# First layers and attention of a three-layer network in one block on one core

## Chip, cores and metric

The kernel runs on one core of a Trainium2 chip. The metric is the device time of one execution in microseconds (us). The kernel before took 893.43 us in the median of 3 runs (891.24 to 893.94).

Engines: TensorE (PE; PEld is its weight load), VectorE (DVE), ScalarE (ACT), GpSimd (POOL) and SyncE (SP, which here only issues DMAs). Each engine takes its instructions in the order in which they are written, and semaphores connect the engines.

## The reference

There are 16 sequences of 256 tokens with 256 features. Each goes through three layers and a rotation; nothing crosses from one sequence to another. All is fp32.

```python
# layer 0, layer norm over a whole sequence, scale and shift from a small network on t
out = silu(scale * layer_norm(x, gamma, beta) + shift)
out = out @ W_in + b_in
out = silu(scale * layer_norm(out, gamma, beta) + shift)
x = out @ W_out + b_out + x
# layer 1, one of three small networks by condition[b] in {0, 1, 2}; "sr" has three products
x = token_norm(x + network_of[condition](x)) * gamma + beta
# layer 2
x = ln(x) * (1 + scale) + shift                          # "x3" in the kernel
scores = q @ k.T / 4 + attention_bias                    # 16 heads of 16
scores = where(src_mask, -inf, scores)
x = x + (softmax(scores) @ v) @ Wo + bo
x = x + gelu2((ln(x) * g2 + beta2) @ W1 + b1) @ W2 + b2  # 256 -> 1024 -> 256
# layer 3 rotates pairs of features by theta and phi
```

The attention bias is 16 x 16 x 256 x 256 fp32, 64 MB in all; it is by far the largest input.

## The kernel before

The program has four blocks, one after the other, with a barrier of all engines between them: `conditioning` (weights, scale and shift, to about 35 us), `first_layers` (layers 0 and 1 and the first norm of layer 2), `attention`, and `feed_forward`. Behind the first two blocks the barrier also clears the block's semaphores (`cleanup_on_exit`). The on-chip memory (SBUF) of one block is given back when it ends: the tiles of `attention` lie where those of `first_layers` were. x3, the result of `first_layers`, stays in memory for all 16 sequences.

**First layers.** Four lanes work on four sequences at a time, in four turns. The work of one sequence is cut into 41 stages, and the list `SLOT` gives each a slot. A lane starts 11 slots after the one before it, a turn is 44 slots long, and `run_stages` (L420) writes each engine's instructions in this order, for the middle turns in a hardware loop. The stages that matter here:

- X_IN: PE transposes x, DVE takes the statistics, and POOL computes xb = x + b_out (L770, 128x512).
- NORM0_U, NORM0_V (DVE, L695 and L701): the two passes of the normalisation; POOL computes the reciprocal root (L759) between them. L701 reads two tiles from SBUF. NORM1_U and NORM1_V are the same for the second norm.
- Y (ACT, L599) writes y from the product with W_in, Y_STATS (DVE, L666) takes its statistics.
- X1, X1_T: the sum with xb; POOL adds the next bias (L780).
- HIDDEN_MM, GELU, HIDDEN2_MM, GELU2, OUT1: the network chosen by `condition`; OUT1's product is L524.
- SUM (DVE, L715), token norms (L643, L637, L741), X3 (POOL, L791 and L794): z times the root plus the shift gives x3.
- NEXT_ADA loads the lane's next scale and shift. SP loads a lane's next x as soon as the x before it has been read.

Each lane has two of the eight banks of PE's accumulator memory (PSUM) and own tiles xb, f, v, y, x2, z, xs, x1, ada.

**Attention.** The work is cut into bursts of 8 heads by 128 queries: four bursts to a sequence, 64 in all. A burst has four units of two heads. Each burst needs its bias, 1 MB, in one of four buffers. SP loads a buffer again when the burst that used it has been scored. The steps of a burst:

- mask (POOL, L1283): adds the mask (0 or -2^100) to the burst's bias, two instructions of 128x1024.
- scores (PE, L1002): 12 matmuls, from q and from the keys set apart by head (`k_apart`).
- bias (DVE, L1193): adds the masked bias to the scores and takes the row minimum. Then exp (ACT, L1100), turn (PE, L1013), copies (ACT L1107, DVE L1201), apply (PE, L1030), the way back and the norm.

Per sequence come the transposes of x (PE, L954), projections to q, k and v with three matmuls to each product (L379 to L381), their splitting in two parts (ACT, DVE), the key separation on POOL (L1268, four instructions; the first two serve the first two bursts), x3 + bo on POOL (L1274), mask bits (L1259) and, every second sequence, the splitting of an eighth of the feed-forward weights on POOL (L1289, L1291). The order is written out by hand: `UNIT_AT`, `BURST_AT` and `BATCH_AT` give each step a tick relative to its unit, burst or sequence (8 ticks to a unit, 32 to a burst, 128 to a sequence), and every engine's instructions are written by going through the ticks. The first sequence's projections are written ahead of all ticks.

`mask_bias`, the step that the change cuts up, before:

```python
pool.wait_ge(bias_in[y % BURSTS], 16 * (b + 1))
for half in range(2):
    part = bias[:, y % BURSTS, half * BU:(half + 1) * BU, :]
    last = pool.tensor_tensor(part, part, mask_sum[b % LANES][:, c:c + 1, :].to_broadcast([P, BU, S]), ALU.add)
last.then_inc(bias_masked, 1)
```

**Feed-forward.** Two lanes, eight pairs of sequences; the change gives its tiles other places in memory and nothing else.

## Time and profile before

| | |
|---|---|
| Median of 3 runs | 893.43 us |
| The profiled execution's own time | 895.5 us |
| Its span, first to last instruction | 893.8 us |
| Mean granted PE clock | 0.944 of full |
| PE busy | 785.0 us, 88% |
| DVE busy | 658.4 us, 74% |
| ACT busy | 580.7 us, 65% |
| POOL busy | 631.1 us, 71% |
| First layers | about 35.6 to 266.8 us |
| Attention | about 267.9 to 685.1 us |
| Feed-forward | about 685.4 us to the end |

The span is the time from the first to the last instruction in the trace; the time of the execution has 1.7 us around it. Busy shares over the whole span mix stages with different limits, so the rows below are taken by stage. A wait is named by what ended it; "issue" means that the profile shows nothing that ended it. Matmuls are pipelined, so that a busy PE is not a PE at its peak.

### The profile page before, as it was taken

The page shows a single profiled execution, that of the slowest core. Times are in us where ns is not written, and L with a number is a line of the kernel's source. Part 1 is how long each engine was busy: PE and PEld are TensorE (multiplying, and loading weights), DVE is VectorE, ACT ScalarE, POOL GpSimd, SP SyncE. Part 2 cuts the span into 40 slices and gives each one's busy share as a digit, 9 for nine tenths or more (in the row PEclk, how much of TensorE's full clock was granted, in tenths as well). Part 3 has the DMA queues.
Part 4 walks back from the last instruction along what each step waited for, and adds up shares of the span by engine and source line. Part 5 has one row for each costly group of instructions (what it writes and reads, how often), then busy time and mean ns, then how long its engine had stood idle before and what let it go on. Part 6 is the DMA issues. An engine that isn't in the chain of part 4 may idle for free. (4 is left out here: it accounts for less than half of the span.)

```text
span 893.8 us, 21736 instructions
## 1 busy us (share of the span) xinstructions
PE 785.0 (88%) x7349; PEld 679.8 (76%) x7350; DVE 658.4 (74%) x2217; ACT 580.7 (65%) x1250; POOL 631.1 (71%) x527
## 2 busy tenths in 40 slices
PE   3679779778846999999999999999995999999996
PEld 1657668666735787887888788878773999999996
DVE  4367997998763898997999899989974555555541
ACT  2035556555613888887888788889873766666662
POOL 1133665666557999999999999999981255665563
PEclk9589999989986999999999999999998899999999
DMA  7600111100007556555665555565510000000000
GB/s 275 222 23 26 42 43 35 47 17 21 25 1 231 169 192 192 158 190 160 191 205 177 173 180 181 183 203 156 183 59 1 1 23 23 23 23 23 23 24 24
DMA packets 90001, 92.75 MB, mean 104 GB/s; under 512 B 7532, under 2 KB 85268, under 8 KB 89780
## 3 DMA queue, kind: packets, MB, share of 16 engines
q1 hardware_dynamic: 87860, 87.36, 31.0%
q10 hardware_dynamic: 1728, 3.15, 1.1%
q8 instruction: 53, 0.87, 0.4%
q0 software_dynamic: 320, 1.05, 0.3%
q14 instruction: 40, 0.33, 0.1%
HBM read 87.32 MB, written 4.23 MB: 102 GB/s over the span
## 5 line engine op out<-in xcount | busy, mean ns | idle before, releaser
L1283 POOL TENSOR_TENSOR b_bias<-b_bias,b_mask_sum 128x1024 f32<-128x1024 f32 x128 | 302.0, 2394 | 5.5 <-DMA b_bias<-in_fside_Bx16xSxS 4.2
L1100 ACT ACTIVATE b_prob<-b_prob,b_lowest 128x256 f32<-128x256 f32 x512 | 227.9, 504 | 20.4 <-DVE b_lowest L1193 19.5
L1193 DVE CUSTOM_DVE_ANT_0 b_prob<-ps,b_bias 128x256 f32<-128x256 f32 x512 | 193.3, 419 | 34.0 <-PE ps L1002 24.5
L1013 PE MATMUL ps<-ident,b_prob 128*128 128x128 f32 x1024 | 143.0, 281 | 3.4 <-ACT b_prob L1100 2.2
L1013 PEld LDWEIGHTS ps<-ident,b_prob 128*128 128x128 f32 x1024 | 115.4, 143 | 18.6 <-issue 9.2
L1201 DVE COPY b_pT<-ps 128x512 f32<-128x512 f32 x128 | 87.5, 683 | 2.1 <-PE ps L1013 1.6
L1107 ACT ACTIVATE b_pT<-ps 128x512 f32<-128x512 f32 x128 | 75.7, 591 | 18.5 <-PE ps L1013 18.5
L1002 PE MATMUL ps<-b_k_apart,b_q 32*128 32x512 f32 x768 | 63.7, 433 | 15.4 <-issue 9.5
L379 PE MATMUL ps<-c_h_part,w_ff 128*128 128x256 f32 x256 | 74.2, 290 | 0.8 <-DVE c_h_part L1449 0.8
L380 PE MATMUL ps<-c_h_part,w_ff 128*128 128x256 f32 x256 | 73.5, 287 | 0.0
L381 PE MATMUL ps<-c_h_part,w_ff 128*128 128x256 f32 x256 | 73.4, 287 | 0.0
L379 PE MATMUL ps<-w_ff,c_act_part 128*128 128x256 f32 x256 | 73.0, 285 | 0.0
L381 PE MATMUL ps<-w_ff,c_act_part 128*128 128x256 f32 x256 | 72.5, 283 | 0.0
L380 PE MATMUL ps<-w_ff,c_act_part 128*128 128x256 f32 x256 | 72.4, 283 | 0.0
L1030 PE MATMUL ps<-b_pT,b_v 128*32 128x128 f32 x2048 | 69.3, 276 | 1.4 <-DVE b_ctx L1217 1.1
L1459 DVE TENSOR_TENSOR c_act_part<-c_act,c_act_part 128x512 fp32r<-128x512 f32 x64 | 47.3, 740 | 30.6 <-ACT c_act_part L1420 29.3
L1030 PEld LDWEIGHTS ps<-b_pT,b_v 128*32 128x32 f32 x2048 | 52.1, 110 | 12.8 <-issue 8.6
L1489 POOL TENSOR_TENSOR x<-x,rows 128x512 f32 (+1 forms) x16 | 23.6, 1473 | 52.5 <-DVE c_norm L1442 52.5
L1403 ACT ACTIVATE c_h<-ps,vecs 128x256 f32<-128x256 f32 x32 | 16.3, 560 | 67.3 <-PE ps L1372 67.3
L578 ACT ACTIVATE a_f<-a_v,shift,scale 128x256 f32<-128x256 f32 x64 | 34.9, 593 | 38.6 <-DVE a_v L701 38.4
L759 POOL TENSOR_TENSOR a_st<-a_st,halves 128x1 f32<-128x1 f32 x32 | 24.5, 767 | 44.6 <-DVE a_st L692 44.6
L1002 PEld LDWEIGHTS ps<-b_k_apart,b_q 32*128 32x128 f32 x768 | 33.0, 187 | 29.0 <-issue 24.9
(200 smaller groups left out, 2135.9 us busy)
## 6 DMA issues: line engine op xcount, KB each, us to landing
b_bias<-in_fside_Bx16xSxS SPq DMA_DIRECT2D x64, 1024.0 KB, 5.3
x_lane<-in_x SPq DMA_DIRECT2D x16, 256.0 KB, 2.7
out<-c_rot SPq DMA_DIRECT2D x16, 256.0 KB, 2.1
a_ada<-ada_scratch ACTq DMA_DIRECT2D x12, 256.0 KB, 3.1
b_ff_raw<-in_ff SPq DMA_DIRECT2D x8, 256.0 KB, 5.3
rows<-in_rows SPq DMA_DIRECT2D x1, 1152.0 KB, 12.3
p_w<-in_L_cond_W SPq DMA_DIRECT2D x1, 1024.0 KB, 9.4
w_sr_w<-in_sr_w SPq DMA_DIRECT2D x2, 512.0 KB, 7.9
```

The lines of the kernel that those rows point to most:

```text
L379: pe.matmul(out, lhs[0], rhs[0], start=first, stop=False)
L380: pe.matmul(out, lhs[0], rhs[1], start=False, stop=False)
L381: return pe.matmul(out, lhs[1], rhs[0], start=False, stop=last)
L1002: last = pe.matmul(ps[:, S_BANK + e, :], q_part[l][row:row + 2 * HD, qh, m, c * P:(c + 1) * P], k_apart[l][row:row + 2 * HD, m, kh, :, :]. ...
L1013: last = pe.transpose(ps[:, T_BANK + x % 2, j * P:(j + 1) * P], prob[:, x % NP_, j * P:(j + 1) * P], t["ident"][:, :])
L1030: last = pe.matmul(ps[h * VT:(h + 1) * VT, V_BANK, g * P:(g + 1) * P], v_tile[b % LANES][:, kc, m * BH + head, :], pT[:, (BU * y + head // ...
L1100: act.activation(prob[:, r, j * S:(j + 1) * S], prob[:, r, j * S:(j + 1) * S], ACT.Exp, bias=lowest[:, r, j:j + 1], scale=-1.0).then_inc(e ...
L1107: act.activation(pT[:, x % NPT, :, :].rearrange("p j q -> p (j q)"), ps[:, T_BANK + x % 2, :], ACT.Copy).then_inc(copied[x % 2], 1)
L1193: dve.tensor_tensor_reduce(prob[:, r, j * S:(j + 1) * S], ps[:, S_BANK + e, j * S:(j + 1) * S], bias[:, y % BURSTS, 2 * e + j, :], -1.0, 3 ...
L1201: dve.tensor_copy(pT[:, x % NPT, :, :].rearrange("p j q -> p (j q)"), ps[:, T_BANK + x % 2, :]).then_inc(copied[x % 2], 1)
L1283: last = pool.tensor_tensor(part, part, mask_sum[b % LANES][:, c:c + 1, :].to_broadcast([P, BU, S]), ALU.add)
L1459: dve.tensor_tensor(a_part[l][:, 1, 2 * j:2 * j + 2, :], act_[l][:, 2 * j:2 * j + 2, :], a_part[l][:, 0, 2 * j:2 * j + 2, :].bitcast(F32), ...
```

## The change

- `first_layers` and `attention` no longer have blocks of their own: each returns functions that write an engine's instructions of one tick, and `first_and_attention` goes through one common series of ticks for both. A slot of the first layers is 7 ticks; the attention's tick 0 is tick 1526 of the series. At the same tick the attention's steps are written first. There is no barrier and no clearing of semaphores between the two; the clearing now stands between attention and feed-forward.
- The loop of the first layers is written out in full. `MOVED` shifts 43 single stages of sequences 10 to 15 by -34 to +35 ticks.
- Sequence 0's projections, keys and mask bits get ticks of their own (`FIRST_AT`), from -815 to -18: its x is transposed at -274, its scores come at -34 as before. The last lane's last x3 (sequence 15) stands at tick 21 of the attention's count, its last product at -91.
- SP issues the loads of the masks and of the first three bursts' bias at the start, ahead of the x loads of the second turn. These three bursts are masked in quarters (128x512 each), twelve instructions, at the ticks `EARLY_MASK_AT`. The fourth buffer is loaded when lane 0 has finished.
- Memory is shared by hand (`Place`): the open region (x and key parts, q of even sequences, probabilities, masks, three bias buffers) lies beside the first layers; other attention tiles lie where lanes were, and their first writers wait for the x3 of that lane's last sequence (`lane_done`). PSUM banks are renumbered, and their first users wait for the lane's last sum or last Gelu.
- To make room, a lane's x2 and xs use xb's memory and z uses y's. So xb = x + b_out moves from slot 0 to slot 14 (stage X_BIAS), and Y waits for x3 of the lane's sequence before.
- SP's load of a lane's next x still waits for xb, which now comes at slot 14.

```diff
+SLOT_TICKS = 7
+ATTENTION_AT = 1526
+EARLY_MASK_AT = (-812, -770, -690, -622, -544, -502, -436, -396, -356, -316, -302, -276)
+MOVED = {
+    (15, 10): -7, (35, 10): 4, (36, 10): -3, (7, 11): -3, (15, 11): -14, (17, 11): 7, (34, 11): 6, (40, 11): 3,
...
+    (37, 15): 7, (38, 15): 7, (41, 15): 35,
+}
...
 SLOT = (0, 1, 1, 2, 2, 3, 5, 7, 7, 10, 14, 14, 14, 15, 17, 18, 18, 19, 20, 20, 22, 24, 26, 28, 30, 33, 36,
-        37, 40, 43, 44, 45, 49, 51, 51, 52, 53, 54, 55, 56, 63)
+        37, 40, 43, 44, 45, 49, 51, 51, 52, 53, 54, 55, 56, 63, 14)
...
+class Place:
+    def __init__(self, nc, at, size):
+        self.nc, self.at, self.end = nc, at, at + size
+
+    def tile(self, name, shape, dt=F32):
+        made = self.nc.alloc_sbuf_tensor_at(name, shape, dt, offset=self.at)
+        self.at += -(-int(np.prod(shape[1:])) * (1 if dt == U8 else 4) // 32) * 32
+        assert self.at <= self.end, name
+        return made
...
+LANE = 7 * 2048 + 288
+OPEN = 28 * 2048 + 1184
...
-            with nc.cleanup_on_exit():
-                first_layers(nc, a, t, ps, ada)
-        with ExitStack() as ctx:
-            t["ff"] = sb("w_ff", [P, 2, DC * FF + FC * D], F32R, ctx)
-            attention(nc, a, t, ps)
-            feed_forward(nc, a, t, ps, out)
...
+        lane_at = [lanes_at + LANE * ((l + 1) % LANES_A) for l in range(LANES_A)]
+        lanes = [Place(nc, at, LANE) for at in lane_at]
+        places = [Place(nc, lane_at[0], LANE), Place(nc, lane_at[1], 2 * LANE),
+                  Place(nc, once_at, lanes_at + LANE - once_at)]
+        open_place = Place(nc, once_at - OPEN, OPEN)
+        t["ff"] = places[-1].tile("w_ff", [P, 2, DC * FF + FC * D], F32R)
+        ff_end = places[-1].at
+        with nc.cleanup_on_exit():
+            first_and_attention(nc, a, t, ps, ada, lanes, places, open_place)
+        feed_forward(nc, a, t, ps, out, [Place(nc, once_at - OPEN, OPEN),
+                                         Place(nc, ff_end, lanes_at + LANES_A * LANE - ff_end)])
...
-def by_route(eng, route, body):
-
+def by_route(eng, cond, b, body, neither=None):
+
+    route = eng.value_load(cond[0:1, b:b + 1])
...
+def first_and_attention(nc, a, t, ps, ada, lanes, places, open_place):
+
+    one = first_layers(nc, a, t, ps, ada, lanes)
+    two = attention(nc, a, t, ps, places, open_place, one)
+    ticks = range(ATTENTION_AT + two.ticks)
+
+    block = nc.Block()
+    with block:
+        @block.sync
+        def _(sp):
+            one.early(sp)
+            two.early(sp)
+            one.sync(sp)
+            two.sync(sp)
+
+        @block.tensor
+        def _(pe):
+            stages, pieces = one.tensor(pe), two.tensor(pe)
+            for k in ticks:
+                pieces(k - ATTENTION_AT)
+                stages(k)
...
-    def run_stages(eng, stage):
-
-        apart = TURN_SLOTS // LANES_A
...
-        with eng.Fori(0, TURNS - ahead) as i:
-            for k in range(first, first + TURN_SLOTS):
-                slot(k, i, range(ahead + 1))
...
+    places = {}
+    for turn in range(TURNS):
+        for l in range(LANES_A):
+            for s_, slot in enumerate(SLOT):
+                at = SLOT_TICKS * (TURN_SLOTS * turn + TURN_SLOTS // LANES_A * l + slot)
+                places.setdefault(at + MOVED.get((s_, LANES_A * turn + l), 0), []).append((at, l, s_, turn))
+
+    def in_order(stage):
+
+        def at(tick):
+            for _at, l, s_, turn in sorted(places.get(tick, ())):
+                stage(s_, turn, l)
+        return at
...
-        x2 = per_lane("a_x2", [P, TC, D])
-        z = per_lane("a_z", [P, TC, D])
-        xs = per_lane("a_xs", [P, TC, D])
...
+    z = [tile[:, :, :] for tile in y]
+    x2 = xs = xb
...
+            elif st_ == Y:
+                act.wait_ge(s["y_mm"], n)
+                if i:
+                    act.wait_ge(s["x3"], n - LANES_A)
...
+    EARLY = BURSTS - 1
+    X_BANK, S_BANK, T_BANK, V_BANK = 0, 1, 5, 7
+    LAST = B - LANES_A
...
+    def lane_done(eng, l):
+
+        eng.wait_ge(before.x3, LAST + l + 1)
...
+    def early(sp):
+        sp.dma_start(head_rows[:, :], a["head_rows"]).then_inc(once_in, 16)
+        for b in range(LANES):
+            load_mask(sp, b)
+        for y in range(BURSTS - 1):
+            load_bias(sp, y)
+
+    def sync(sp):
+        lane_done(sp, 0)
+        load_bias(sp, BURSTS - 1)
...
+        def turn_x(b):
+            pe.wait_ge(before.x3, b + 1)
+            if b == 0:
+                pe.wait_ge(before.summed[0], TURNS)
...
+            if y:
+                pe.wait_ge(scored, 2 * BU * y)
+            else:
+                pe.wait_ge(before.summed[1], TURNS)
+                pe.wait_ge(before.hidden[2], TURNS)
...
+        def turn(x):
+            pe.wait_ge(exped, 2 * (x + 1))
+            if x >= 2:
+                pe.wait_ge(copied[x % 2], x // 2)
+            if x == 0:
+                pe.wait_ge(before.summed[2], TURNS)
+            if x == 1:
+                pe.wait_ge(before.hidden[3], TURNS)
...
+        def copy_turned(x):
+            act.wait_ge(turned, x + 1)
+            if x < NPT:
+                lane_done(act, LANES_A - 2)
...
+        def mask_part(y, piece, of):
+            b, _m, c = burst_of(y)
+            n = BH // of
+            if piece == 0:
                 pool.wait_ge(q["mask"], b + 1)
                 pool.wait_ge(bias_in[y % BURSTS], 16 * (b + 1))
...
+            part = bias[y % BURSTS][:, piece * n:(piece + 1) * n, :]
+            done = pool.tensor_tensor(part, part, mask_sum[b % LANES][:, c:c + 1, :].to_broadcast([P, n, S]), ALU.add)
+            if piece == of - 1:
+                done.then_inc(bias_masked, 1)
...
+            for y in bursts(k, "mask"):
+                if y >= EARLY:
                     mask_bias(y)
...
+            for n, early in enumerate(EARLY_MASK_AT):
+                if k == early:
+                    mask_part(n // 4, n % 4, 4)
...
+FIRST_AT = {
+    "x_mm": -274, "x_hi": -287, "x_lo": -276, "q_mm": -253, "q_hi": -255, "q_lo": -229, "k_mm": -224, "k_hi": -228,
+    "k_lo": -186, "v_mm": -108, "v_in": -72, "keys": -99, "bo": -92, "ones": -18, "mask_bits": -815,
+}
```

The functions for the other engines and stages are the same instructions as before, indented anew.

## Rows read from the trace of the kernel before

**Rows 1.** Busy us by stage: PE, PEld, DVE, ACT, POOL, then granted clock, DMA share, GB/s.

```profile
80.00:240.00 160.00, 134.79 (x612) 111.08 (x610) 144.38 (x428) 88.96 (x145) 98.30 (x112) 0.94 0.11 34
240.00:258.00 18.00, 13.63 (x60) 10.73 (x60) 12.33 (x35) 5.97 (x12) 10.51 (x14) 1.00 0.01 1
258.00:267.70 9.70, 0.00 (x0) 0.00 (x0) 5.41 (x17) 0.00 (x0) 4.49 (x6) 0.67 0.00 0
284.30:666.00 381.70, 368.57 (x4648) 305.18 (x4645) 341.47 (x1369) 325.31 (x775) 378.47 (x232) 0.98 0.56 174
```

**Rows 2.** Timeline of the hand-over: start, us, engine, line, operation [idle before <- releaser].

```profile
255.91 1.99 PE L524 MATMUL ps<-w_sr_w,a_f 128*128 128x256 f32 x8 [0.93 <-ACT a_f L585]
265.50 1.26 POOL L794 TENSOR_TENSOR x<-a_z,a_ada 128x512 f32<-128x512 f32 x1
267.94 0.88 PE L954 MATMUL ps<-ident,x 128*128 128x128 f32 x3 [10.04 <-PEq L108]
```

**Rows 3.** Timeline of the attention's first masks and scores.

```profile
275.31 4.69 POOL L1283 TENSOR_TENSOR b_bias<-b_bias,b_mask_sum 128x1024 f32<-128x1024 f32 x2 [4.23 <-DMA b_bias<-in_fside_Bx16xSxS]
282.70 1.65 PE L1002 MATMUL ps<-b_k_apart,b_q 32*128 32x512 f32 x12 [5.76 <-POOL b_k_apart L1268]
```

**Rows 4.** Waits of POOL from 275 to 666 us (total us, times, longest).

```profile
POOL b_bias L1283 <- DMA b_bias<-in_fside_Bx16xSxS: 4.2, 1, 4.2
```

**Rows 5.** Groups of POOL by line, 284 to 665 us: busy us, mean ns.

```profile
L1283 POOL TENSOR_TENSOR b_bias<-b_bias,b_mask_sum 128x1024 f32<-128x1024 f32 x126 | 297.3, 2394 | 1.3
L1274 POOL TENSOR_TENSOR x<-x,rows 128x512 f32<-128x512 f32 x15 | 19.3, 1289 | 0.0
```

**Rows 6.** Timeline of POOL: keys of two sequences that lie two apart.

```profile
426.10 2.71 POOL L1268 TENSOR_SCALAR b_k_apart<-b_k,b_of_pair 128x512 fp32r<-128x512 f32 x4
475.09 2.71 POOL L1268 TENSOR_SCALAR b_k_apart<-b_k,b_of_pair 128x512 fp32r<-128x512 f32 x4
```

**Rows 7.** Timeline: scores of bursts 39 and 43; keys and scores of the last sequence.

```profile
521.51 0.97 PE L1002 MATMUL ps<-b_k_apart,b_q 32*128 32x512 f32 x12
545.07 0.97 PE L1002 MATMUL ps<-b_k_apart,b_q 32*128 32x512 f32 x12
...
647.44 2.73 POOL L1268 TENSOR_SCALAR b_k_apart<-b_k,b_of_pair 128x512 fp32r<-128x512 f32 x4
648.94 0.97 PE L1002 MATMUL ps<-b_k_apart,b_q 32*128 32x512 f32 x12 [1.80 <-issue]
```

**Rows 8.** DMA issues: count, KB each, median us to landing.

```profile
b_bias<-in_fside_Bx16xSxS SPq DMA_DIRECT2D x64, 1024.0 KB, 5.3
```

**Rows 9.** Timeline: L770 of one lane beside L701 of another, in the first turn.

```profile
51.01 1.26 POOL L770 TENSOR_TENSOR a_xb<-x_lane,rows 128x512 f32<-128x512 f32 x1
51.07 1.75 DVE L701 SCALAR_TENSOR_TENSOR a_v<-a_v,a_st,betaT 128x512 f32<-128x512 f32 x1 [0.44 <-POOL a_st L759]
```

**Rows 10.** Groups of DVE by line, 35 to 267 us: busy us, mean ns.

```profile
L701 DVE SCALAR_TENSOR_TENSOR a_v<-a_v,a_st,betaT 128x512 f32<-128x512 f32 x32 | 29.5, 921 | 2.6 <-POOL a_st L759 2.5
```

**Rows 11.** Line L701 over the whole run: ns min/median/max.

```profile
L701 DVE SCALAR_TENSOR_TENSOR a_v<-a_v,a_st,betaT x32: 733/746/1750, 39.2 to 237.6; 128x512 f32<-128x512 f32 x32
```

**Rows 12.** Timeline: L770 of lane 1; Y, x3 and Y statistics of lane 0.

```profile
89.84 1.27 POOL L770 TENSOR_TENSOR a_xb<-x_lane,rows 128x512 f32<-128x512 f32 x1
92.19 0.84 ACT L599 ACTIVATE a_y<-ps,vecs 128x256 f32<-128x256 f32 x2
92.30 1.26 POOL L794 TENSOR_TENSOR x<-a_z,a_ada 128x512 f32 x1 [0.19 <-POOL a_z L791]
93.32 0.68 DVE L666 BATCH_NORM_STATS2 a_bn<-a_y 128x6 f32<-128x512 f32 x1
```

**Rows 13.** Waits of DVE from 80 to 235 us, those for "issue".

```profile
DVE a_x L715 <- issue: 0.2, 1, 0.2
```

**Rows 14.** Timeline of DVE from the attention to the feed-forward.

```profile
684.36 0.69 DVE L1179 TENSOR_TENSOR x<-ps,x 128x512 f32<-128x512 f32 x1 [3.02 <-PE ps L381]
685.37 0.75 DVE L1430 BATCH_NORM_STATS2 c_bn<-x 128x6 f32<-128x256 f32 x2 [0.32 <-PEq L828]
```

More of the change, by code:

```diff
@@ L8 @@
 from contextlib import ExitStack
+from dataclasses import dataclass
+from typing import Callable
 import numpy as np
@@ new lines, in first_layers, with sem @@
+    places = {}
[9 more added lines that the diff above has]
+        return at
+    def sem(name):
+        return nc.alloc_semaphore(name)
@@ new lines, in per_lane @@
+    def per_lane(name, shape, dt=F32):
+        return [lanes[l].tile(f"{name}{l}", shape, dt) for l in range(LANES_A)]
+    x = t["x"]
+    xb = per_lane("a_xb", [P, TC, D])
+    f = per_lane("a_f", [P, 4, S])
+    v = per_lane("a_v", [P, DC, S])
+    y = per_lane("a_y", [P, DC, S])
+    z = [tile[:, :, :] for tile in y]
+    x2 = xs = xb
+    x1 = per_lane("a_x1", [P, TC, D])
+    adab = per_lane("a_ada", [P, 2, D])
+    st = per_lane("a_st", [P, 2, 8])
+    bn = per_lane("a_bn", [P, TC, 6])
@@ L801 @@
+    return Stage(sync, tensor, scalar, vector, gpsimd, early=early, x3=s["x3"], summed=r["y1"], hidden=r["g2"])
+@dataclass
+class Stage:
+    sync: Callable
+    tensor: Callable
+    scalar: Callable
+    vector: Callable
+    gpsimd: Callable
+    early: Callable = None
+    ticks: int = 0
+    x3: object = None
+    summed: list = None
+    hidden: list = None
 TICK = 8
@@ new lines, in attention, with sem @@
+    TURNS = B // LANES_A
+    EARLY = BURSTS - 1
+    X_BANK, S_BANK, T_BANK, V_BANK = 0, 1, 5, 7
+    LAST = B - LANES_A
+    def sem(name):
+        return nc.alloc_semaphore(name)
+    here, (first, second, last) = open_place.tile, [place.tile for place in places]
+    x_part = here("b_x", [P, 2, DC, S], F32R)
+    k_part = here("b_k", [P, DC, 2, S], F32R)
+    v_tile = [tile(f"b_v{l}", [P, TC, NH, VT]) for l, tile in enumerate((second, last))]
+    q_part = [tile(f"b_q{l}", [P, 2, DC, S], F32R) for l, tile in enumerate((here, second))]
@@ new lines, in attention @@
+    ctxT = first("b_ctxT", [P, 2 * P])
+    ctx_rows = [first(f"b_ctx{l}", [P, TC, D]) for l in range(LANES)]
+    NPT = 2 * BU
+    pT = second("b_pT", [P, NPT, 2 * TC, P])
+    c_part = last("b_c", [P, 2, DC, S], F32R)
+    FP = (DC * FF + FC * D) // PAIRS
+    ff_raw = second("b_ff_raw", [P, FP])
+    q = {n: sem(f"b_{n}") for n in (
+        "x_mm", "q_mm", "k_mm", "v_mm", "c_mm", "o_mm", "x_hi", "q_hi", "k_hi", "c_hi",
+        "x_lo", "q_lo", "k_lo", "v_in", "c_lo", "x4", "mask", "x3b")}
@@ new lines, in attention, with burst_of, on_act, units @@
+    ff_in, ff_hi, ff_lo = sem("b_ff_in"), sem("b_ff_hi"), sem("b_ff_lo")
+    def burst_of(y):
+        return y // BURSTS, y % BURSTS // 2, y % 2
+    def on_act(x):
+        return x % 2 == 0
+    def units(k, what):
+        for e in range(BU):
+            x, rest = divmod(k - UNIT_AT[what][e], TICK)
+            if rest == 0 and x % BU == e and 0 <= x < B * UNITS:
+                yield x
+    def bursts(k, what):
+        y, rest = divmod(k - BURST_AT[what], TICK * BU)
+        return range(y, y + 1) if rest == 0 and 0 <= y < B * BURSTS else ()
@@ L1310, in feed_forward @@
+        return at
+    return Stage(sync, tensor, scalar, vector, gpsimd, early=early, ticks=TICK * UNITS * (B + 2))
+def feed_forward(nc, a, t, ps, out, places):
     vecs, rows = t["vecs"], t["rows"]
@@ L1316, in per_lane @@
         def per_lane(name, shape, dt=F32):
-            return [ctx.enter_context(nc.sbuf_tensor(f"{name}{l}", shape, dt)) for l in range(LANES)]
+            return [places[l].tile(f"{name}{l}", shape, dt) for l in range(LANES)]
         def sem(name):
```

1403 lines of the change are left out of this document (677 added, 726 removed), and 4 rows, old and new, of the table MOVED.

## The prediction

> **What bounds the kernel now.** I read the busy times by stage first. From 80 to 240 us the first layers keep VectorE (DVE) busy for 144.4 of 160 us and GpSimd (POOL) for 98.3: DVE sets the pace and POOL has 60 us to spare [rows 1]. Then the four lanes run out of work. From 240 to 258 us no engine is above 76%, and from 258 to 267.7 us only DVE (5.4 us) and POOL (4.5 us) have anything to do [rows 1]. Next, the timeline of the hand-over: the last matmuls of the last lane end at 257.90 us, its last x3 at 266.76, and TensorE (PE) turns the first x of the attention at 267.94 after 10 us of nothing [rows 2]. Then the attention starts as a chain: bias and mask have to arrive, POOL masks the first burst from 275.31, only then separates the keys, and the first scores start at 282.70, after 5.8 us in which PE waited for those keys [rows 3]. So 24.8 us lie between the last product of the first layers and the first scores.
>
> In the attention POOL is the bound. From 275.3 us on it waits for nothing (its only recorded wait is the 4.2 us for the first bias) and is busy for 378.5 of 381.7 us; 126 mask additions of 2.39 us are 297 us of it [rows 1, 4, 5]. The keys come round every 48.99 us per two sequences [rows 6]. Where POOL happens to be ahead, the other engines take 23.56 us for a sequence, so 47.1 for two [rows 7]. The gate is the keys: they start at 647.44, the first half is ready after about 1.36 us, and the sixteenth sequence's scores follow at 648.94 with 1.8 us of idle PE before them; the trace calls that idle "issue", the times name POOL [rows 7].
>
> **The change, part by part.** The sum runs against the profiled execution (span 893.8 us, its own time 895.5); the median of the runs is 893.4, and I subtract the same microseconds from it. A measurement of this kernel tells about 0.3% (2.7 us) from no change.
>
> *Barrier, loads, first sequence.* Bias, mask bits, projections and keys of sequence 0 now lie inside the first layers. Their work (36 projection matmuls, 4 DVE passes, some 2.3 us of ScalarE, 2.7 + 1.3 us of POOL) has the holes from 240 to 258 us as cover: PE leaves 4.4 us there, DVE 5.7, POOL 7.5 [rows 1]. In PE's order the first scores stand behind the last lane's last product, whose end was 257.90. Three 1 MB bias loads and two mask loads leave SP's queue ahead of the x loads of the second turn; a bias load lands in 5.3 us [rows 8] and the second of those x is read at 89.84 [rows 12], so they cost nothing. The first scores then start at 257.9 plus D, where D collects what the first layers lose:
>
> - Twelve mask additions of a quarter burst (128x512, the shape of L770, 1.26 us) go onto POOL between ticks 714 and 1250, where POOL is idle for 38% of the time [rows 1]. They can still hold DVE. A DVE instruction that started 0.06 us behind such an addition took 1.75 us instead of 0.75 [rows 9, 11]. Lower end: L701's mean of 921 against a median of 746 ns is 5.6 us lost in 32 [rows 10, 11]; set beside the 48 POOL additions of this size that is 0.12 us each, 1.4 us for twelve. Upper end: each holds a pass for 1.0 us, 12 us. Taken: 2, nearer the mean.
>  The Trainium skill (GPSIMD Engine Reference, Key points) says that GpSimd shares its SBUF interfaces with VectorE, with contention for VectorE instructions that have two SBUF inputs; L701 is one, and the trace agrees (1.75 us). Taken for every piece this would make D 10 us longer and the sum 879.
> - ScalarE's Y step of a lane now waits for the lane's previous x3, because z shares y's memory: 12 new waits, with the Silu and Gelu steps of other lanes queued behind, and DVE's Y statistics waiting for Y. Now x3 ends at 93.56, 1.4 us after Y starts at 92.19, and the statistics start at 93.32, 0.3 us after Y ends [rows 12]. Unaltered, 93.56 + 0.84 would make the statistics 1.1 us late, 13 us in twelve. But x + b_out of the next lane (L770, 1.27 us) stands directly ahead of x3 on POOL [rows 12], and the change moves it 14 slots later. That brings x3 to about 92.3, and the wait costs about 0.1. Ends 0 and 13; taken 1.
> - The same move takes L770 away from behind L701 in the ramp, where that held DVE for 1.0 us at each of four such pairs, one of them in [rows 9]: a gain of 0 to 4, taken 2.
> - The first layers' loop is unrolled. That is costed at nothing, between 0 and a gain of 0.2: DVE's longest wait for "issue" from 80 to 235 us, with the loop's edges in it, is 0.2 us [rows 13].
> - Sequence 0's work among the last lanes: 0 to 5 (its PE time of about 4.6 us if nothing covers it), taken 1.
>
> D = 2 + 1 - 2 + 1 = 2. First scores at 260 instead of 282.7: **-22.7 us**.
>
> *Lane 3's tail.* Its last 4.7 us of DVE work (5.4 less the sum that precedes the scores [rows 1]) now share DVE with the first bursts, whose DVE need leaves about 10% idle. Ends 0 and 4.7, taken **+2**.
>
> *POOL's work in the attention.* Three bursts (14.1 us) are gone before it starts. What is late next is not POOL at once. With the first scores at T, burst 0 is read by about T + 6, its buffer is refilled in 5.3 us and masked in 4.7, x gets its bias in 1.3 and half the keys come after 1.36: T + 18.7, wanted at T + 23.6, so POOL leads by 4.9 us [rows 5, 7, 8]. It cannot lead by more, as the buffer is handed back by the scores; of the 14.1 us banked the rest turns into waiting of POOL. Each pair of sequences (with its 1.9 us slice of the feed-forward weights) eats 48.99 - 47.12 = 1.87 us, so the lead lasts for five or six sequences, and over the seven pairs to the last sequence 13.1 - 4.9 = 8.2 us of gating are left. Scores of sequence 15: T + 15 x 23.56 + 8.2 = T + 361.6, now T + 366.2 [rows 3, 7]: **-4.6 us**. Ends: 0 (the lead is lost in crowded first bursts) and -12.8 (POOL never gates).
>
> *Cleanup.* The barrier with the clearing of semaphores moves from ahead of the attention to behind it. The plain barrier there took 0.32 us from DVE to DVE [rows 14], the clearing one 1.14 from POOL's end at 266.76 to 267.90 [rows 2]: **+0.8**, ends 0 and 2. The feed-forward is untouched.
>
> Sum: -22.7 + 2 - 4.6 + 0.8 = -24.5. Profiled time 895.5 to 871.0; median 893.4 to **868.9 us**.
>
> **Rivals.** All four are counted against 868.9.
> *A, crowding.* Queues are in order, and DVE sat at 90% before the tail. If eight of the twelve pieces hold a pass for 1.0 us (6 more than taken) and sequence 0's work costs 3 and not 1, D is 10, not 2: 877. For it: the 1.75 us pass [rows 9]. Against: most DVE passes have their median length although POOL works 61% of that stage.
> *B, more than forecast.* The first turn shortens by the full 4 us and POOL's lead holds for longer, because PE also runs at its higher clock through the first bursts (the first 12 score matmuls took 1.65 us, later ones 0.97 [rows 3, 7]): 862.
> *C, slower than before.* The new wait of Y takes the barrier's place. It decides from the point where x3 comes over 2 us after Y would have started. If x3 stays as late as now and a quarter mask of 1.26 us stands in front of it each time, DVE stalls 1.1 + 1.26 = 2.4 us in each of 12 lane turns: +28, so 868.9 - 1 + 28 = 896. For it: x3 does end after Y starts today. Against: L770 no longer stands there [rows 12].
> *D, the early masks free nothing.* POOL only waits for buffers later, the third term is 0 and not -4.6, and lane 3's tail costs its full 4.7 and not 2: 876. For it: the lead is capped at 4.9 us. Against: POOL's work, not its buffers, sets today's pace [rows 4].
>
> **Chances.** Forecast (864 to 873) 0.62; A 0.15; B 0.11; D 0.07; C 0.03; 0.02 for neither. The range 860 to 879 leaves out C and the ends of A and B. Faster by over 0.3%: 0.95; within: 0.01; slower: 0.04.
>
> **What would show it.** Right: first scores at 258 to 263 us; no PE gap over 3 us between 240 and 275; POOL with short waits for bias loads in the first four or five sequences and none later; keys of the last sequence 360 to 363 us behind the first scores; Y waits for POOL by under 0.5 us each. Wrong: DVE idle before the Y statistics by over 1 us (C); long L701 or L686 passes beside the new additions and first scores after 266 (A); POOL dense from the first scores on (D); PE never idle ahead of a sequence's first scores (B).

## The result and the profile after

| | before | after |
|---|---|---|
| Median | 893.43 us (3 runs; 893.3 with a fourth taken beside the changed kernel) | 880.01 us (4 runs, 878.03 to 882.79) |
| Profiled execution, its own time | 895.5 us | 880.48 us |
| Span | 893.8 us | 878.7 us |

The ratio is 0.986 with a 95% interval of 0.983 to 0.988: the kernel is faster by 13.4 us. The forecast was 24.5 us, 868.9 us, and the range (860 to 879) ends below the result. So the direction was right and the size was not. Measured again (run 11), the changed kernel took 878.51 us, ratio 0.986.

Three instants place the difference. The first scores start at 264.43 us, forecast 260, before 282.70. The scores of the last sequence start at 634.95, which is T + 370.5 (T is the first scores); forecast T + 361.6, before T + 366.2. From there to the end of the span it is 243.7 us, before 244.8. The profiled sum is -18.3 + 4.3 - 1.1 = -15.1 us, where the forecast had -22.7 + (2 - 4.6) + 0.8. The two starts of scores in the changed kernel:

```profile
264.43 0.97 PE L1096 MATMUL ps<-b_k_apart,b_q 32*128 32x512 f32 x12
634.95 0.97 PE L1096 MATMUL ps<-b_k_apart,b_q 32*128 32x512 f32 x12 [1.76 <-issue]
```

The busy times of the changed kernel by stage (columns as in [rows 1]):

```profile
80.00:240.00 160.00, 133.87 (x608) 109.15 (x606) 148.56 (x414) 88.41 (x143) 114.39 (x123) 0.94 0.11 33
240.00:258.00 18.00, 15.89 (x73) 12.67 (x72) 12.95 (x38) 8.82 (x16) 9.35 (x12) 0.91 0.21 75
258.00:267.70 9.70, 7.40 (x48) 6.04 (x46) 9.02 (x24) 2.22 (x4) 7.42 (x10) 1.00 0.00 1
264.00:284.00 20.00, 13.14 (x85) 9.90 (x83) 19.56 (x62) 9.44 (x22) 14.03 (x15) 0.74 0.21 61
300.00:650.00 350.00, 339.98 (x4374) 282.32 (x4369) 317.26 (x1269) 302.00 (x720) 347.02 (x214) 1.00 0.57 178
```

DVE is the third pair. From 80 to 240 us it is busy for 148.6 us instead of 144.4 although it has fewer instructions there (414, not 428): its passes became longer. From 264 to 284 us, the first sequence of the attention, DVE is "busy" for 19.56 of 20 us and POOL has 6 us of idle time. From 300 to 650 us POOL is busy for 347.0 of 350 us, to the hundredth what it was before. So the attention's pace is untouched, and all that differs up to the last sequence was decided before 300 us.

The long DVE passes look like this. First a quarter mask and a V pass (the second pass of a normalisation; L774, formerly L701), on the timelines of POOL and DVE:

```profile
149.26 0.98 POOL L822 TENSOR_TENSOR a_st<-a_st,halves 128x1 f32<-128x1 f32 x1 [1.83 <-DVE a_st L765]
150.21 1.27 POOL L1401 TENSOR_TENSOR b_bias<-b_bias,b_mask_sum 128x512 f32<-128x512 f32 x1
...
150.41 1.62 DVE L774 SCALAR_TENSOR_TENSOR a_v<-a_v,a_st,betaT 128x512 f32<-128x512 f32 x1
```

The pass takes 1.62 us instead of 0.75 and ends 0.55 us behind the mask. It is the pair of [rows 9] again, with a mask in place of x + b_out. Then the last lane's tail, first POOL:

```profile
269.59 0.86 POOL L822 TENSOR_TENSOR a_rs<-a_rv,halves 128x2 f32<-128x2 f32 x1 [0.60 <-DVE a_rv L728]
270.43 4.84 POOL L1401 TENSOR_TENSOR b_bias<-b_bias,b_mask_sum 128x1024 f32<-128x1024 f32 x2
279.89 0.86 POOL L822 TENSOR_TENSOR a_rs<-a_rv,halves 128x2 f32<-128x2 f32 x1 [4.61 <-DVE a_rv L728]
280.91 0.93 POOL L853 TENSOR_SCALAR a_y<-a_y,a_rs 128x256 f32<-128x256 f32 x2 [0.16 <-POOL a_rs L822]
281.92 1.29 POOL L856 TENSOR_TENSOR x<-a_y,a_ada 128x512 f32<-128x512 f32 x1
283.30 0.62 POOL L1372 TENSOR_SCALAR b_mask_sum<-b_mask 128x512 f32<-128x512 uint8 x1
284.00 4.73 POOL L1401 TENSOR_TENSOR b_bias<-b_bias,b_mask_sum 128x1024 f32<-128x1024 f32 x2
288.68 1.30 POOL L1391 TENSOR_TENSOR x<-x,rows 128x512 f32<-128x512 f32 x1
289.90 0.51 POOL L1366 MEMSET b_v<- 128x480 f32 x1
290.34 0.17 POOL L1367 MEMSET b_v<- 128x32 f32 x1
290.44 2.71 POOL L1385 TENSOR_SCALAR b_k_apart<-b_k,b_of_pair 128x512 fp32r<-128x512 f32 x4
```

and DVE beside it:

```profile
270.89 4.66 DVE L805 SCALAR_TENSOR_TENSOR a_xb<-a_xb,a_rs,rows 128x256 f32<-128x256 f32 x2
275.59 0.75 DVE L716 BATCH_NORM_STATS2 a_bt<-a_xb 128x6 f32<-128x256 f32 x2
276.26 0.68 DVE L1309 COPY b_pT<-ps 128x512 f32<-128x512 f32 x1
```

The mask of burst 3 (270.43) holds the X2 passes of sequence 15 (L805, scale and shift of the first token norm), which take 4.66 us instead of 0.88. DVE is late by 3.8 us, POOL then idles for 4.61 us on DVE's variance (L728), and behind that wait, in POOL's queue, stand the last x3, the mask bits, the mask of burst 4 (284.00) and the keys of sequence 1 (290.44). From there POOL runs without a gap.

### The profile page after: what moved, and what is told of

Read it like the earlier page. It is cut to its first block and busy times, and to the rows that moved or that the text cites. A ratio compares the mean times of both kernels' runs of the same rounds, so it can differ in the third digit from the quotient of the medians.

```text
span 878.7 us, 21523 instructions
## 1 busy us (share of the span) xinstructions
PE 781.7 (89%) x7349; PEld 675.4 (77%) x7349; DVE 669.7 (76%) x2216; ACT 582.0 (66%) x1249; POOL 634.1 (72%) x532
## 5 line engine op out<-in xcount | busy, mean ns | idle before, releaser
L1401 POOL TENSOR_TENSOR b_bias<-b_bias,b_mask_sum 128x1024 f32<-128x1024 f32 (+1 forms) x134 | 304.7, 2313 | 1.3
L822 POOL TENSOR_TENSOR a_st<-a_st,halves 128x1 f32<-128x1 f32 x32 | 24.5, 766 | 72.6 <-DVE a_st L765 72.6
L1552 ACT ACTIVATE c_act<-ps,vecs 128x256 f32<-128x256 f32 x128 | 52.9, 464 | 1.9 <-PE ps L420 1.8
```

Source lines behind the costliest of these rows:

```text
L1401: done = pool.tensor_tensor(part, part, mask_sum[b % LANES][:, c:c + 1, :].to_broadcast([P, n, S]), ALU.add)
L1552: last = act.activation(act_[l][:, m, :], bank(l, j)[:, (m % 2) * S:(m % 2 + 1) * S], ACT.Gelu_apprx_sigmoid, bias=vecs[:, VEC["ff_b1"] + ...
```

## Experiments

The theories when the runs were made. **H**: DVE passes with two SBUF inputs are held by a running POOL instruction, and the masks' cost lies there. **Q**: the total is set by the order of POOL's queue, by the instant at which its dense work (the keys of sequence 1) starts. **A**, rival: crowding, here by sequence 0's own work alone. **K**, rival of H: a general slowdown by contention.

**1. The hold by itself.** A kernel of its own, output zeros: per group three DVE passes of one kind, and on POOL one instruction of 128x1024 (an addition or a scale) or none. Shortened:

```python
dve.memset(six[:, 6 * g:6 * g + 6], 0.0).then_inc(dve_done, 1)
for r in range(3):
    dve.scalar_tensor_tensor(to, x, col[:, 0:1], y, ALU.mult, ALU.add)  # or another kind
# POOL, released by the memset:
pool.tensor_tensor(p_o[:, 0:1024], p_a, p_b, ALU.add)
```

> A kernel of its own: it computes nothing of the reference (the output is zeros). In each of 18 groups DVE runs three passes of 128x512 (0.5 to 0.8 us each) while POOL runs one instruction of 128x1024 (an addition of two SBUF tiles, or a scale of one tile), or nothing. Six kinds of DVE pass: two SBUF inputs, one SBUF input with a constant, statistics of one SBUF input, one PSUM and one SBUF input, a copy from PSUM, and a one-column pass with SBUF inputs. Theory H (hold): a DVE pass with two SBUF inputs that starts while the POOL addition runs does not end before that addition does; so the second of the three lasts over 1.5 us instead of 0.75, and passes with an input in PSUM or with one SBUF input keep their length within 0.1 us. Rival K (general contention for memory): every kind with an SBUF input is stretched by a like share (10 to 40%), none is held to the end of POOL's instruction. On the POOL side H leaves open whether the addition is itself lengthened; K expects it to be longer than 2.4 us in every group with SBUF traffic.

Measured, each line over all its instructions (ns, least/median/most):

```profile
L88 DVE SCALAR_TENSOR_TENSOR d_two_sbuf<-x,col,y x9: 736/740/2830, 5.9 to 14.1; 128x512 f32<-128x512 f32 x9
L90 DVE TENSOR_SCALAR d_one_sbuf_scalar<-x x9: 406/414/2559, 14.8 to 20.5; 128x512 f32<-128x512 f32 x9
L92 DVE BATCH_NORM_STATS2 d_sbuf_stats<-x x9: 669/677/684, 20.8 to 26.4; 128x6 f32<-128x512 f32 x9
L94 DVE TENSOR_TENSOR d_psum_and_sbuf<-ps,y x9: 680/681/682, 27.0 to 32.5; 128x512 f32<-128x512 f32 x9
L98 DVE SCALAR_TENSOR_TENSOR d_column_two<-col x9: 209/215/2302, 39.3 to 43.5; 128x1 f32<-128x1 f32 x9
L68 POOL TENSOR_TENSOR p_o<-p_a,p_b x6: 2342/2360/2711, 6.1 to 39.5; 128x1024 f32<-128x1024 f32 x6
```

Held to the end of POOL's addition: two SBUF inputs (2.83 us), two inputs of one column each (2.30 instead of 0.21), and, against my expectation, the SBUF-to-SBUF scale with one tensor input (2.56 instead of 0.41). They end 0.55, 0.02 and 0.28 us behind POOL's. Not held at all: statistics (669 to 684 ns), PSUM with SBUF (within 2 ns), and the copy from PSUM (681 to 682 ns). K falls: it is one kind or none, nothing in between. It works in the other direction too: the addition that began during a two-input pass took 2.71 us, beside PSUM passes 2.34. The Trainium skill (SBUF — State Buffer, "SBUF: two separate sides") says that VectorE and GpSimd share one pair of ports as an exclusive lock, held for the whole instruction by whoever starts first. It names VectorE instructions in a 2-port performance mode, and those with two SBUF inputs beside a GpSimd instruction that reads SBUF. The runs agree for two inputs (2.83 and 2.30 us); the scale was held as well (2.56 us), but no trace here shows in which mode it ran.

**2. The mask of burst 3 behind the last x3.**

```diff
-                if y >= EARLY:
+                if y > EARLY:
                     mask_bias(y)
+            if k == 22:
+                mask_bias(EARLY)
```

> One edit: the mask of burst 3 (two additions of 128x1024 on POOL) stands behind the x3 of sequence 15 in POOL's queue and no longer ahead of it. Theory H (a POOL addition holds DVE passes with two SBUF inputs, and that sets the total): the X2 pass of sequence 15 (4.66 us for two in the changed kernel) is back to 0.9, x3 of sequence 15 ends at about 277.5 instead of 283.2, scores of burst 2 at about 278.6 instead of 282.4, all later instants and the total are 3.8 us earlier: about 876. Theory Q (the order of POOL's queue: from burst 4 on POOL paces everything, so only the instant at which the mask of burst 4 starts, now 284.0, decides): the X2 pass is also back to 0.9, but POOL has to do the mask of burst 3 after x3, so the mask of burst 4 starts at 282 to 283.5 and the total falls by 0.5 to 2: about 878.5 to 879.5. Crowding by sequence 0's work (rival A of the prediction) expects the first scores unchanged at 264.4 and nothing of the rest.

Measured: 882.24 us, ratio 0.988 (0.986 to 0.990). X2 took 0.88 us and the scores of burst 2 started at 278.8, as H says; the last x3 ended at 280.0, 3.2 us earlier than in the changed kernel where H had 5.7. And the total did not fall. On POOL:

```profile
279.98 4.72 POOL L1401 TENSOR_TENSOR b_bias<-b_bias,b_mask_sum 128x1024 f32<-128x1024 f32 x2
284.79 0.62 POOL L1372 TENSOR_SCALAR b_mask_sum<-b_mask 128x512 f32<-128x512 uint8 x1
285.49 4.72 POOL L1401 TENSOR_TENSOR b_bias<-b_bias,b_mask_sum 128x1024 f32<-128x1024 f32 x2
```

The mask of burst 4 starts at 285.49, where the changed kernel has 284.00 and both theories had hoped for less, the keys at 291.90, 1.5 us later, and the last sequence's scores 1.35 us later. H is right about the hold and wrong about the total; Q named what decides, but its instant and its total missed too.

**3. The mask of burst 4 ahead of the last x3.**

```diff
+                if y == EARLY:
+                    mask_bits(1)
+                    mask_bias(BURSTS)
```

(and both left out at their old places; `mask_bias(BURSTS)` is the mask of burst 4)

> One edit: the mask bits of sequence 1 and the mask of burst 4 stand directly behind the mask of burst 3 in POOL's queue, ahead of the last norm root and x3 of sequence 15. Theory Q: POOL's idle time of 4.6 us between 275.3 and 279.9 is filled, the mask of burst 4 starts before 277 instead of at 284.0, the keys of sequence 1 come at about 286 instead of 290.4, and from then on POOL paces as before, so the total falls by 3 to 5: about 876. Theory H (the holds of DVE passes set the total): the last lane's tail waits longer behind two masks, x3 of sequence 15 ends later than 283.2, and the total is the same or 1 to 4 higher: 880 to 884.

Measured: 878.03 us, ratio 0.984 (0.982 to 0.985); its profiled execution 877.2 against 880.5. The mask of burst 4 waited 0.16 us for its bias, at 276.26, so the data are there 11.8 us behind the first scores, as I had forecast (T + 11.3). The keys came at 288.08 instead of the expected 286:

```profile
288.08 1.36 POOL L1385 TENSOR_SCALAR b_k_apart<-b_k,b_of_pair 128x512 fp32r<-128x512 f32 x2 [1.90 <-DVE b_k L1265]
```

POOL now waits 1.90 us for DVE's part of the keys. DVE ends it at 287.9 here, where X2 is still held, and at 283.5 in run 2, where it is not. The last scores moved by 2.39 us, the keys by 2.36. The medians alone would not tell this run from the changed kernel (0.983 to 0.988).

**4. The twelve early masks left out.** The scores of bursts 0 to 2 carry no mask here.

```diff
+            if y < EARLY:
+                if piece == of - 1:
+                    pool.sem_inc(bias_masked, 1)
+                return
```

> The twelve early mask additions (bursts 0 to 2) are left out of the computation, only their semaphore is still counted, so the scores of three bursts of sequence 0 carry no mask. Theory H: the first scores start at about 259.5 instead of 264.4, because 5 us of held DVE passes between 140 and 235 us are gone. Rival A (crowding by sequence 0's own work after 236 us): the first scores move by under 2 us, to 262.5 or later. Theory Q for the total: what is gained ahead of the first scores arrives in full, since POOL's later work is the same: the total falls by as much as the first scores, about 875 (H) or 878 (A).

Measured: 879.7 us in a single execution, first scores at 263.07. This can't be read from the start of the profile: in this execution the first layers began 3.2 us later (last section). For the same reason the single total decides nothing between 875 and 878. From the statistics of sequence 7's x to the first scores it takes 144.44 us, against 149.96 in the changed kernel and 148.19 in run 5, which has the early masks and the same late start.

The changed kernel and run 5 do the same work in this stretch, and still 1.8 us lie between them. They show in one group of matmuls and in the granted clock (third number from the end of a stage's row), first the changed kernel, then run 5:

```profile
250.57 5.41 PE L590 MATMUL ps<-a_f,w_sr_w 128*128 128x256 f32 x16 [1.27 <-ACT a_f L678]
250.00:260.00 10.00, 9.43 (x35) 7.73 (x36) 6.78 (x22) 1.65 (x5) 4.39 (x7) 0.83 0.31 107
253.21 3.72 PE L590 MATMUL ps<-a_f,w_sr_w 128*128 128x256 f32 x16 [1.26 <-ACT a_f L678]
250.00:260.00 10.00, 7.95 (x38) 6.26 (x37) 7.94 (x23) 3.67 (x8) 6.66 (x9) 1.00 0.34 107
```

Run 4 has 1.00 and 3.72 us there, too. So run 5 is the one to compare it with, and the early masks cost 3.7 us; the other 1.7 us of the changed kernel are PE at its lower clock. From 180 to 220 us the clock differs between runs 4 and 5 as well (0.99 and 0.91), so a part of the 3.7 may be the clock; the runs can't separate that. Time that DVE passes last beyond their median, from 140 to 268 us, is about 9.5 us without the early masks and 17.1 with them: half of what is held arrives at the first scores. Rival A is left with under 1 us: 144.4 to the first scores stand against 143.8 to the end of the last product in the kernel before.

**5. POOL waits for X2, then masks burst 3.**

```diff
+                    if y == EARLY:
+                        pool.wait_ge(before.x2, B)
```

> One edit: the mask of burst 3 keeps its place in POOL's queue, but POOL waits ahead of it for the X2 pass of sequence 15, so that the two don't meet. If a pass with two SBUF inputs and a POOL instruction exclude each other, as the isolated run shows, X2 takes 0.9 us instead of 4.7, the mask runs from 271.9 to 276.6 in time that POOL otherwise idles away, and x3 of sequence 15 ends at 280.0 instead of 283.2. Theory Q (POOL's queue decides): the mask of burst 4 starts at 280.7 instead of 284.0, the keys of sequence 1 at about 287 instead of 290.4, and the total falls by 3 to 3.5: about 876.5. Theory H alone (the held pass decides, not POOL's backlog) was wrong for the total in the run with the late mask; it would expect here what that run gave, about 882.

Measured: 877.69 us, ratio 0.982 (0.980 to 0.984). The mask ran at 272.81 for 4.71 us, X2 was not held, and the keys started at 288.17 (expected 287) in an execution with the late start. The interval still touches the changed kernel's.

**6. POOL's holes filled.** Half of that mask at tick -110, mask bits and x + bo of sequence 1 moved ahead.

```diff
+            if k == -110:
+                mask_part(EARLY, 0, 2)
...
+                    mask_bits(1)
+                    pool.wait_ge(before.x2, B)
+                    mask_part(EARLY, 1, 2)
+                    residual_bias(1)
```

> Four edits in POOL's queue, none in what is computed: the first half of the mask of burst 3 goes into POOL's idle time at 257.6 us (behind x3 of sequence 13), the mask bits of sequence 1 stand behind the last RSTD2, the second half waits for X2 of sequence 15 as in the run before, and x + bo of sequence 1 follows it ahead of the last RSTD3. Theory Q: POOL's idle time from 257 to 280 falls from 7.6 us to about 3, the keys of sequence 1 start at about 285.4, and every instant behind them and the total are 4.5 to 5 us earlier than in the changed kernel: about 875.5. A rival: DVE's splitting of those keys, at 282.7 to 283.5 in the run with the late mask, or PE's, becomes the gate; then POOL waits ahead of the keys and the gain stops at 3.

Measured: 875.18 us, ratio 0.979 (0.976 to 0.981). The first scores come 1.8 us later than in run 5. That is not the half mask, which runs at 260.38: the group L590 takes 5.37 us here and not 3.72 (granted clock 0.83 from 250 to 260 us), and PE is 1.79 us late from 258.6 on. The keys of sequence 1 start at 288.03, still 0.14 us earlier than in run 5. Later first scores with a total no worse: the first scores don't decide.

**7. x + b_out waits in the first turn.**

```diff
                     pool.wait_ge(s["t2"], n - LANES_A)
+                else:
+                    pool.wait_ge(s["v1" if l else "v0"], max(l, 1))
```

> One edit: in the first turn x + b_out (POOL, 1.26 us) waits for the V pass of DVE that it held in four places (1.75 instead of 0.75 us each, at 39.6, 51.5, 62.9 and 73.1 us). My prediction counted 2 us for getting these two apart; the change moved the instruction in the list but not in time. If the ramp runs lane after lane on that path, each pass is 1.0 us shorter and the stages of the later lanes come up to 1.0, 2.0, 3.0 and 4.0 us earlier, and the first scores 2 to 4 earlier (about 261 to 262.5). If the lanes run beside each other and something else sets their start, as the almost equal starts of both kernels' x statistics suggest, the instants behind move by under 1 us.

Measured: 882.59 us, ratio 0.988 (0.985 to 0.991), no gain. The pass at 51.5 takes 0.75 us and the hold of the four is gone; x statistics of sequences 3 and 4 come 1.4 and 1.6 us earlier, those of sequence 5 0.3 later. In between PE's granted clock fell to its lower level for a while (66 to 74 us: 0.79, in the changed kernel's profile 1.00), and 3.2 us of waiting for PE grew to 5.2. So the gain was there and was gone a turn later. Whether the clock took it or the lanes would have closed up anyway, this run can't tell.

**8. Early masks undone, all in turn.**

```diff
-                if y >= EARLY:
-                    mask_bias(y)
+                mask_bias(y)
```

(and `EARLY_MASK_AT` not used)

> The twelve early quarter masks are undone: bursts 0 to 2 are masked like all others, at their ordinary places in POOL's queue (the whole computation is done). By hold: no pass of the first layers is held by them, so lanes 3's last product is 5 us earlier (about 257.5). By Q: POOL has 14.1 us more to do from then on and only about 7.6 us of idle time to do it in, so the keys of sequence 1 come at about 292 to 296 instead of 290.4, and the total is 881 to 886, 1 to 6 above the changed kernel. If early masks cost as much as they bank, the total is 878 to 881.

Measured: 883.00 us, ratio 0.987 (0.985 to 0.990). That is the expected range, but the interval overlaps the changed kernel's, so in the total the early masks' gain is not shown. First scores at 263.09, those of burst 1 only 14.7 us later, keys of sequence 1 at 297.90. Of the 7.5 us by which its keys are later than in the changed kernel 3.2 are its late start, and at the statistics of sequence 7's x, ahead of any mask, it is 4.1 us behind. So the early masks keep some 3 to 4 of the 14.1 us that they take off POOL's later queue. Of the rest 3.7 come back as held passes (run 4), and POOL idles for 2.35 and 4.61 us behind the x3 of sequences 13 and 14 where here it idles for 0.62 and not at all. Of the 2.35 some 1.7 belong to the lower clock: run 5, with the same queue there, has 0.64.

**9. The quarters in other places**, behind x3 and, with waits, in POOL's holes.

```diff
-EARLY_MASK_AT = (-812, -770, -690, -622, -544, -502, -436, -396, -356, -316, -302, -276)
+EARLY_MASK_AT = (-812, -748, -671, -594, -502, -436, -356, -276, -230, -229, -160, -159)
```

> The twelve quarter masks keep their number and size and get other places in POOL's queue: eight directly behind an x3 on POOL (where the changed kernel's pieces at 141.8, 194.6, 207.3, 221.3 and 235.4 us held only one-column passes), two in POOL's idle time behind the last V pass (they wait for it), two behind X2 of sequence 13 (they wait for it). Nothing else changes. If the cost of a piece lies in the passes it holds (1.6 us instead of 0.75 for the V passes beside the pieces at 150.2, 163.1 and 175.7), the first scores come 2 to 4 us earlier, at 260.5 to 262.5 with the common start (3.2 us more where the clock is late at the start), and the total falls by as much: about 877. If it is POOL's added work itself, wherever it lies, the first scores and the total stay within 1 us.

Measured: 878.47 us, ratio 0.984 (0.982 to 0.985); first scores at 265.70 with a late start, 0.3 later than run 5. But run 9 has the lower clock from 250 to 260 us (0.83, L590 5.41 us), which the changed kernel has and run 5 has not. From the statistics of sequence 7's x it takes 148.5 us, 1.5 less than the changed kernel, so my 2 to 4 us missed and so did the rival's "within 1". The masks themselves now hold only 1.25 us, but x + b_out and the other bias addition hold 11.0 instead of 7.5: the sum is 16.6 us, in the changed kernel 17.1. In the queue the mask pushed the others onto DVE's passes.

**10. Runs 5 and 9 together**, with the mask bits ahead.

> The pieces as in the run with the pieces apart, and the mask bits of sequence 1 behind the last RSTD2 and the mask of burst 3 behind X2 of sequence 15, as in the runs before. If the start of the keys of sequence 1 on POOL alone sets everything behind it (344.4 to 344.7 us lay between it and the scores of sequence 15 in each run so far), they start 3 to 5 us before those of the changed kernel with the same start, and the total is 4 to 7 us under the changed kernel's, about 873 to 876. If the two effects don't add, because the early lanes only make POOL wait longer, the total equals that of the better of the two alone, about 877.

Measured: 876.21 us, ratio 0.982 (0.980 to 0.984), that of run 5 alone; keys at 287.39, 0.8 us ahead of run 5. The two effects hardly add.

**11. The changed kernel again**, beside runs 9 and 10.

> The changed kernel itself again, beside the two runs above on the same chip, to have a comparison under the same conditions: a ratio of 0.983 to 0.988 to the kernel before, and about 344.5 us from the keys of sequence 1 to the scores of sequence 15 whatever the start.

Measured: 878.51 us, ratio 0.986 (0.984 to 0.988), the same as in the first measurement.

**12. Run 6 again.**

> The version with POOL's idle time filled, measured again in five rounds, as the candidate for the fastest. If the start of the keys of sequence 1 on POOL decides, they start 1.5 to 2.5 us ahead of the changed kernel's 290.5 with the late start of the first layers (as in its first profile, 288.0), or 4 to 5 us ahead with the early one, 344.4 to 344.7 us lie between them and the scores of sequence 15 again, and the ratio to the kernel before is 0.976 to 0.981, 872.5 to 876 us.

Measured: 876.89 us, ratio 0.980 (0.979 to 0.982); the keys at 289.24 where I expected 288 to 289, and 0.9 us above the range that I gave. This version is still the fastest here: its interval and that of run 11 don't meet, 0.6% lie between the two ratios. From runs 5 and 10 it isn't told apart.

**What the runs say together.** The start of sequence 1's keys on POOL against the scores of sequence 15, from the profiles:

```
run        first scores   keys of 1   scores of 15   keys to scores
before        282.70        304.64       648.94          344.30
after         264.43        290.44       634.95          344.51
2             264.51        291.90       636.30          344.40
3             264.48        288.08       632.56          344.48
5             265.38        288.17       632.86          344.69
6             267.18        288.03       632.69          344.66
8             263.09        297.90       642.30          344.39
9             265.70        291.72       636.20          344.47
```

The last column also reads 344.4 to 344.7 in runs 4, 7, 10, 11 and 12, while the first scores lie from 21 to 35 us ahead of the keys. The keys' start carries the result; 304.64 - 290.44 = 14.2 of the 15.1 us. In the kernel before the keys are these (the changed kernel's stand above):

```profile
304.64 0.68 POOL L1268 TENSOR_SCALAR b_k_apart<-b_k,b_of_pair 128x512 fp32r<-128x512 f32 x1
```

## Why the prediction was wrong

**Reading of the kernel before**: it held. DVE paced the first layers, POOL the attention, the hand-over was the cost. Run 8, which has the joined blocks but no early masks, still has a ratio of 0.987, so most of the gain comes without the early masks.

**First scores, forecast 260, measured 264.4.** Of D = 6.5 instead of 2:
- *Early masks*, taken 2, measured 3.7 (runs 4 and 5). This term was mis-sized. I took a value near the mean hold of L701 [rows 10, 11]. Run 1 shows that there is no mean hold: a pass is held to the end of POOL's instruction or not at all, and one-column passes are held as well, which L701's rows couldn't show. Every piece holding a pass in full, the upper end, was too much in its turn: that made D 12. In the changed kernel seven of the twelve pieces hold a pass, for 5.2 us in all, and five hold none; the bias additions of the first layers hold 7.5 us where they held 5.0 in run 4.
- *PE's clock*, put at nothing: 1.7 us. The kernel before had a granted clock of 1.00 from 240 to 258 us [rows 1], the changed kernel 0.91, and L590 took 5.41 us instead of 3.72 (run 4). Whether the change makes the clock fall there isn't shown: it stays at 1.00 from 250 to 260 us in runs 4, 5, 7 and 8 and reads 0.83 in runs 2, 3, 6, 9, 10, 11 and 12.
- *x + b_out off the ramp*, taken -2, measured 0: the changed kernel still has four passes of 1.68 to 1.76 us there. In the list the instruction moved 14 slots; POOL had nothing else in between, and so it ran again right behind the root, beside the pass. In run 7 the pair really was parted, and the gain of 1.5 us did not last.
- *Y waits*, taken 1: Y started 0.1 us behind the last x3 in eleven of twelve cases (0.47 in the other), its statistics at most 0.8 us later than before up to 200 us. ScalarE waited 0.22 to 0.95 us for it in ten of them, in six for more than the 0.5 that I had named. Rival C is out. Giving z its own memory, which would remove the wait, was not tried.
- *Sequence 0's work*, taken 1: under 1, the Y waits included (run 4). 3.7 and 1.7 leave 1.1 of D's 6.5 for these two and for what was lost ahead of the masks.

**From the first scores to the last sequence, forecast 2.6 us less than before, measured 4.3 more.** This is the larger miss, 6.9 us, and it is a step, not a size. I wrote that POOL would lead by 4.9 us because burst 4's bias could be masked as soon as it landed, T + 11.3. It did land then (run 3). But three things stood in POOL's queue ahead of it: the mask of burst 3, which has no early place and which I left out of the timeline; the last lane's root, scale and x3, 3.3 us, which I had priced on DVE alone; and between them the wait for a DVE that this very mask had held, 4.61 us. So the mask of burst 4 started at T + 19.6 and the keys at T + 26.0. Most of the banked 14.1 us went into held passes and POOL's idle time ahead of the dense part, where nothing gets them back (run 8). Rival D, to which I gave 0.07, had the bank lost, but by waits for buffers, and ended at 876. Not one wait of POOL for a bias is on record from 264 to 650 us: its outcome came, its mechanism did not.

**Clean-up**, taken +0.8: the last addition to x ends at 669.75 and the first statistics of the feed-forward start at 671.16, 1.41 us of waiting where it was 0.32 [rows 14]: +1.1, near the forecast. The end part is shorter all the same, and it differs by 2.3 us between two profiles of the changed kernel (243.7 and 241.4 us in run 11), more than this term.

**The test that I had named** for D, POOL dense from the first scores on, was the wrong sign to look for: POOL is dense from 284 us, with 5.2 us of waits before, none of them for bias. Of A's two signs one came, long passes beside the new additions (1.62 us), and the other did not (264.4 us, not after 266): A's mechanism for the masks, at half of its price.

## What to carry to other kernels

When work is taken off the engine that paces a later stage, write down that engine's whole queue from the last free instant to its first dense one, with what every entry waits for; the bank is worth only what makes that dense stretch start earlier. On this chip, work put on an idle POOL beside a busy DVE isn't free: list the DVE passes that read two SBUF operands, one-column ones too, and count each meeting as a hold to the end of POOL's instruction. Before two profiles are compared, look at PE's granted clock in the stretch: 1.7 us of this comparison were nothing else. An instruction moved in the list has moved in time only if something stands between.

## What was not expected of the hardware

A DVE pass of one column, 0.21 us, took 2.30 us beside a POOL addition, and the SBUF-to-SBUF scale with a single tensor input was held like the two-input ones (run 1). The price of a meeting is what is left of the POOL instruction, not the pass.

One program has two starts. In seven of the thirteen profiles of whole kernels the first layers begin 3.2 us later, and it is one group of matmuls. In the changed kernel:

```profile
22.33 3.93 PE L396 MATMUL ps<-p_h,p_w 128*128 128x16 f32 x32
```

and in run 5, where nothing there differs:

```profile
22.41 7.01 PE L396 MATMUL ps<-p_h,p_w 128*128 128x16 f32 x32
```

The 32 matmuls take 1.8 times as long, which is about the ratio of the clock's two levels (2.4 and 1.2 GHz). That it is the clock isn't shown: the records of the granted clock begin with this group, at 22 us, in the profiles with the early start (0.73 from 22 to 30 us), and only at 50 to 59 us in the others, so that the row reads 1.00 there although the matmuls are the slower ones. Instants of two profiles can be compared only after checking which start they had.
